# Two-sample grams in one piece behind all of layer 1, with shared PSUM banks

**Profiler page.** One profiled execution on the slowest core, in us unless ns is written; L12 is line 12 of the kernel. 1 busy time (PEld: TensorE's weight loads), 2 busy tenths in 40 slices (PEclk: granted clock), 3 DMA queues, 4 the chain that ended last, 5 costly groups with the idle time before them and its releaser, 6 DMA issues.

```text
span 464.7 us, 14937 instructions
## 1 busy us (share of the span) xinstructions
PE 396.0 (85%) x6484; PEld 358.0 (77%) x6484; DVE 207.7 (45%) x444; ACT 145.4 (31%) x268; POOL 332.8 (72%) x324
## 2 busy tenths in 40 slices
PE   0586577949999799979999779997899899997998
PEld 0575566949889788879879768887788888897877
DVE  2398424735146444455146443375144553373020
ACT  1355310523215221433215221353114431353123
POOL 5888777777777777777777777777777777777200
PEclk9989879988999899997999899999899999999999
DMA  7999733332333641243333441254323542231000
GB/s 136 238 247 226 211 101 79 91 93 65 93 75 70 95 91 55 69 100 76 91 73 68 96 92 50 77 88 88 84 54 70 98 94 68 75 68 52 25 4 1
DMA packets 31250, 42.17 MB, mean 91 GB/s; under 512 B 11028, under 2 KB 24092, under 8 KB 31224
## 3 DMA queue, kind: packets, MB, share of 16 engines
q1 hardware_dynamic: 18888, 20.64, 22.9%
q0 software_dynamic: 10240, 20.99, 17.0%
q10 hardware_dynamic: 2096, 0.17, 0.4%
HBM read 41.77 MB, written 0.01 MB: 90 GB/s over the span
## 4 chain that ended last, share of the span: by engine, by line
POOL 44%; PE 36%; issue 13%; DMA 6%; POOLq 0%; DVE 0%; ACT 0%; DVEq 0%
POOL gathered L227 44%; PE sel_ps L258 11%; PE mlp_ps L302 8%; PE gram_ps L279 6%; DMA gathered<-table,tile_ids 6%; PE rows_ps L241 3%; PE mlp_ps L308 3%; PE mlp_ps L383 2%; PE mlp_ps L392 1%; PE mlp_ps L287 1%; PE mlp_ps L296 1%; DMA tile_ids<-ids 0%; POOLq L73 0%; DVE pairs L586 0%; POOLq L224 0%
## 5 line engine op out<-in xcount | busy, mean ns | idle before, releaser
L227 POOL DMA_INDIRECT gathered<-table,tile_ids x320 | 332.6, 1040 | 100.4 <-issue 95.4
L258 PE MATMUL sel_ps<-onehot,table_hi 125*128 125x256 f32 x768 | 201.4, 299 | 20.2 <-DVE table_lo L600 17.2
L576 DVE TENSOR_SCALAR onehot<-id_rows,row_no 128x512 fp32r<-128x512 int32 x384 | 163.7, 489 | 97.4 <-PE sel_ps L258 88.6
L258 PE MATMUL sel_ps<-onehot,table_lo 125*128 125x256 f32 x768 | 196.6, 293 | 0.0
L258 PEld LDWEIGHTS sel_ps<-onehot,table_hi 125*128 125x128 f32 x768 | 156.0, 203 | 20.8 <-DVE table_lo L600 17.2
L258 PEld LDWEIGHTS sel_ps<-onehot,table_lo 125*128 125x128 f32 x768 | 155.7, 203 | 0.0
L439 ACT ACTIVATE rows_T<-sel_ps 128x256 f32<-128x256 f32 x96 | 60.3, 644 | 111.4 <-PE sel_ps L258 95.7
L241 PE MATMUL rows_ps<-ident,gathered 128*128 128x128 f32 x320 | 50.0, 289 | 41.4 <-DMA gathered<-table,tile_ids 41.4
L586 DVE STREAM_TRANSPOSE pairs<-gram_ps 128x1024 f32<-128x1024 f32 x16 | 20.0, 1250 | 127.0 <-PE gram_ps L279 104.4
L241 PEld LDWEIGHTS rows_ps<-ident,gathered 128*128 128x128 f32 x320 | 36.8, 145 | 48.6 <-issue 28.7
L427 ACT ACTIVATE rows_T<-rows_ps 128x512 f32<-128x512 f32 x80 | 46.7, 604 | 58.1 <-PE rows_ps L241 55.0
(11 more groups left out here) (23 smaller groups left out, 82.0 us busy)
## 6 DMA issues: line engine op xcount, KB each, us to landing
id_rows<-ids_selected SPq DMA_DIRECT2D x48, 256.0 KB
gathered<-table,tile_ids POOLq DMA_INDIRECT x320, 2.7
pairs<-tables_selected SPq DMA_DIRECT2D x6, 448.0 KB
x<-tables_selected SPq DMA_DIRECT2D x6, 448.0 KB
w_sb<-w SPq DMA_DIRECT2D x1, 1024.0 KB, 12.8
w_sb<-w SPq DMA_DIRECT2D x1, 512.0 KB, 6.6
pairs<-tables_selected SPq DMA_DIRECT2D x6, 52.0 KB
x<-tables_selected SPq DMA_DIRECT2D x6, 52.0 KB
```

Source lines behind the costliest of these rows:

```text
L227: nc.gpsimd.indirect_dma_start(gathered[:, t, g, :], None, tables_gathered[g], bass.IndirectOffsetOnAxis(ap=slot_id, axis=0)).then_inc(chu ...
L258: last_op = nc.tensor.matmul(sel_ps[:, e, 0, :], part[0:SEL_P, 2 * u + e, k, :], onehot[0:SEL_P, h, kk, e, :], start=(k == 0 and part is t ...
L576: last_op = nc.vector.tensor_scalar(onehot[:, h, kk, :, :].rearrange("p e s -> p (e s)"), id_rows[:, slot, :, :].rearrange("p e s -> p (e ...
```

**Old kernel.**

| | before |
|---|---|
| median of 3 runs | 467.35 us |
| the profiled execution's own time | 466.81 us |
| its span in the trace | 464.7 us |
| PE busy (TensorE matmul) | 396.0 us, 85% |
| PEld busy (TensorE weight load) | 358.0 us, 77% |
| POOL busy (GpSimd) | 332.8 us, 72% |
| DVE busy (VectorE) | 207.7 us, 45% |
| ACT busy (ScalarE) | 145.4 us, 31% |
| POOL, L227 gathers | x320, 332.6 us, 1040 ns each |
| PE, L279 grams | x4096, 53.6 us |
| DVE, L586 transposes | x16, 20.0 us, 1250 ns each |
| mean granted TensorE clock | 0.96 of full speed |

**Task.**

```python
e = jnp.stack([tbl_f[ids[:, f]] for f in range(32)], axis=1)      # (2048, 32, 128)
z = jnp.einsum('bfd,bgd->bfg', e, e)[:, iu, ju]                   # pairs f < g: 496
h = jnp.concatenate([z, dense_ctx], axis=1)                       # (2048, 512)
h = jnp.maximum(h @ W_top1 + b_top1, 0.0)                         # 512 x 512
h = jnp.maximum(h @ W_top2 + b_top2, 0.0)                         # 512 x 256
y = h @ W_top3                                                    # 256 x 1
```

**Change tried.**

- A gram matmul takes two samples at once: 64 columns against 64, which gives a 64x64 block with the two wanted 32x32 grams on its diagonal. 64 matmuls for a tile instead of 128. Samples are laid out four by four, so the load of `dense` is split in four and `move_x0` puts the columns back in order.
- DVE reads the wanted quarters with four transposes of 32 partitions for a tile, where one of 128 partitions did it. The last pair keeps 32x32 grams and one transpose.
- All of layer 1 runs ahead of the first tile's grams, which are one piece. Layer 2 runs right behind the last chunk, then the next step's unit 0 of the selection, then layer 3, then the second tile's grams in one piece.
- The PSUM banks of turned chunks and of the layers are now the same two (`work_ps`), with waits to match; the selection's results alternate between two banks, and ACT moves both tables of a unit with one instruction.
- The order of turns and selections within a step shifts: chunk 1 before unit 1, the two turns of the pairs behind chunks 2 and 5, chunk 6 behind unit 4.

```diff
-        rows_ps = psum("rows_ps", [P, 2, CHUNK, P])
+
         sel_ps = psum("sel_ps", [P, 2, 2, PAIR])
-        gram_ps = psum("gram_ps", [P, P // 4, N_FEAT])
-        mlp_ps = psum("mlp_ps", [P, 2, 2, PAIR])
-
-        def turned_ps(t):
-
-            return mlp_ps[:, 1 - t, :, :].rearrange("p a (b s) -> p (a b) s", s=P)
+        gram_ps = psum("gram_ps", [P, 4 * 16 * N_FEAT])
+        work_ps = psum("work_ps", [P, 2, CHUNK, P])
+
+        chunk_bank = [0, 1, 0, 0, 1, 0, 0, 1, 0, 1]
+        pairs_bank = [1, 1]
+
+        def layer_ps(bank, n):
+            return work_ps[:, bank, 2 * n:2 * n + 2, :].rearrange("p a s -> p (a s)")
+
+        def doubles():
+            return gram_ps[:, :].rearrange("p (s a g) -> p s a g", a=2, g=N_FEAT)
+
+        def singles(t):
+            return gram_ps[:, t * P * N_FEAT // 4:(t + 1) * P * N_FEAT // 4].rearrange("p (s g) -> p s g", g=N_FEAT)
...
             def gram_part(t, first, n):
...
                 for s in range(first, first + n):
-                    for j in range(4):
-                        rows = rows_T[:, t, j * (P // 4) + s, :]
-                        last_op = nc.tensor.matmul(gram_ps[32 * j:32 * j + 32, s, :], rows, rows,
+                    for j in range(2):
+                        rows = rows_T[:, t, 4 * s + 2 * j:4 * s + 2 * j + 2, :].rearrange("p a g -> p (a g)")
+                        last_op = nc.tensor.matmul(gram_ps[64 * j:64 * j + 64, 64 * s:64 * s + 64], rows, rows,
                                                    start=True, stop=True)
                 return last_op
 
-            def turn_pairs(i, o, t):
+            def gram_singles(t):
+
+                for s in range(P // 4):
+                    for j in range(4):
+                        rows = rows_T[:, t, 4 * s + j, :]
+                        last_op = nc.tensor.matmul(singles(t)[32 * j:32 * j + 32, s, :], rows, rows,
+                                                   start=True, stop=True)
+                last_op.then_inc(gram_done, 1)
...
             def selects(i, o):
                 turn(i, o, 0)
-                turn_pairs(i, o - 1, 0)
+                turn(i, o, 1)
                 select(i, o, 1)
-                turn(i, o, 1)
                 turn(i, o, 2)
+                pe.wait_ge(chunk_moved, at(i, o, 2 * NC, 2))
+                turn_pairs(i, o - 1, 0, pairs_bank[0])
                 select(i, o, 2)
-                turn_pairs(i, o - 1, 1)
                 turn(i, o, 3)
                 turn(i, o, 4)
                 select(i, o, 3)
                 turn(i, o, 5)
+                pe.wait_ge(chunk_moved, at(i, o, 2 * NC, 5))
+                turn_pairs(i, o - 1, 1, pairs_bank[1])
+                select(i, o, 4)
                 turn(i, o, 6)
-                select(i, o, 4)
                 turn(i, o, 7)
                 select(i, o, 5)
                 turn(i, o, 8)
...
             with pe.Fori(0, n_pairs - 2) as i:
                 selects(i, 1)
-                gram0_layer1(i, 1)
+                layer1_first(i, 1)
+                layer1_second(i, 1)
+                gram_waits(i, 1, 0)
+                gram_part(0, 0, 32).then_inc(gram_done, 1)
                 turn(i, 1, 9)
+                layer2(i, 0)
                 select(i, 2, 0)
-                gram1_layer2(i, 1)
                 layer3(i, 0)
+                gram_waits(i, 1, 1)
+                gram_part(1, 0, 32).then_inc(gram_done, 1)
...
             selects(0, last)
-            gram0_layer1(0, last)
+            layer1_first(0, last)
+            layer1_second(0, last)
+            gram_waits(0, last, 0, both=True)
+            gram_singles(0)
             turn(0, last, 9)
-            gram1_layer2(0, last)
-            turn_pairs(0, last, 0)
+            layer2(0, last - 1)
+            gram_waits(0, last, 1, both=True)
+            gram_singles(1)
             layer3(0, last - 1)
+            turn_pairs(0, last, 0, 0)
             pe.wait_ge(y_ready, last)
-            turn_pairs(0, last, 1)
+            turn_pairs(0, last, 1, 1)
...
+                    for q in range(4):
+                        quadrant = slice(32 * q, 32 * q + 32)
+                        last_op = nc.vector.transpose(pairs[quadrant, t, :, :],
+                                                      doubles()[quadrant, :, q % 2, :].rearrange("p s g -> p g s"))
+                    last_op.then_inc(gram_read, 1)
```

More of the change, by code:

```diff
@@ L236, in turn @@
                 pe.wait_ge(chunk_in[t][c], at(i, o, 16 * n, 16 * n))
-                if not (known_first(i, o) and cc < 2):
-                    pe.wait_ge(chunk_moved, at(i, o, 2 * NC, cc - 1))
+                if cc == 0 and not known_first(i, o):
+                    pass
+                elif cc == 1 and not known_first(i, o):
+                    pe.wait_ge(sel_moved, at(i, o, UNITS, 1))
+                elif cc in (3, 6, 8):
+                    pe.wait_ge(chunk_moved, at(i, o, 2 * NC, {3: 3, 6: 6, 8: 7}[cc]))
+                elif cc == 2:
+                    pe.wait_ge(chunk_moved, at(i, o, 2 * NC, 1))
+                elif cc == 5:
+                    pe.wait_ge(chunk_moved, at(i, o, 2 * NC, 4))
+                elif known_first(i, o) and cc > 1:
+                    pe.wait_ge(chunk_moved, {4: 2, 7: 5, 9: 8}[cc])
+                elif cc in (4, 7):
+                    pe.wait_ge(x0_ready, at(i, o - 1, 2, {4: 1, 7: 2}[cc]))
+                elif cc == 9:
+                    pe.wait_ge(x1_ready, at(i, o - 1, 2, 1))
                 for g in range(n):
-                    last_op = nc.tensor.transpose(rows_ps[:, cc % 2, g, :], gathered[:, t, first + g, :],
+                    last_op = nc.tensor.transpose(work_ps[:, chunk_bank[cc], g, :], gathered[:, t, first + g, :],
                                                   ident[:, :])
@@ L248, in select @@
                     pe.wait_ge(onehot_ready, at(i, o, 2 * UNITS, 2 * u + h + 1))
+                    if h == 0 and u >= 2:
+                        pe.wait_ge(sel_moved, at(i, o, UNITS, u - 1))
+                    elif h == 0 and not known_first(i, o):
+                        pe.wait_ge(sel_moved, at(i, o - 1, UNITS, UNITS + u - 1))
                     for e in range(2):
[L250 to L254, removed]
                         for kk in range(K_HALF):
@@ L257, in select, with gram_waits @@
                             for part in (table_hi, table_lo):
-                                last_op = nc.tensor.matmul(sel_ps[:, e, 0, :], part[0:SEL_P, 2 * u + e, k, :],
+                                last_op = nc.tensor.matmul(sel_ps[:, u % 2, e, :], part[0:SEL_P, 2 * u + e, k, :],
                                                            onehot[0:SEL_P, h, kk, e, :],
[L260 to L267, removed]
+                                                           start=(e == 0 and k == 0 and part is table_hi),
+                                                           stop=(e == 1 and k == SEL_K - 1 and part is table_lo))
+                    last_op.then_inc(onehot_used, 1)
+            def gram_waits(i, o, t, both=False):
                 pe.wait_ge(chunk_moved, at(i, o, 2 * NC, NC * (t + 1)))
-                pe.wait_ge(sel_moved, at(i, o, N_SEL, N_SEL))
-                if not (known_first(i, o) and t == 0):
+                pe.wait_ge(sel_moved, at(i, o, UNITS, UNITS))
+                if not (known_first(i, o) and t == 0) and not (both and t == 1):
                     pe.wait_ge(gram_read, at(i, o, 2, t))
@@ L295, in layer3, with layer1, layer2 @@
                 for k in range(K3):
-                    last_op = nc.tensor.matmul(mlp_ps[0:1, 0, 0, :], w3_sb[:, k:k + 1], x2[:, k, :],
+                    last_op = nc.tensor.matmul(layer_ps(1, 0)[0:1, :], w3_sb[:, k:k + 1], x2[:, k, :],
                                                start=(k == 0), stop=(k == K3 - 1))
                 last_op.then_inc(y_done, 1)
[L300 to L310, removed]
+            def layer1(i, o, m):
+                for n in range(2):
+                    for k in range(K1):
+                        first = (2 * m + n) * P
+                        last_op = nc.tensor.matmul(layer_ps(1 - m, n), w1_sb[:, k, first:first + P],
+                                                   x0[:, k, :], start=(k == 0), stop=(k == K1 - 1))
+                last_op.then_inc(x1_done, 1)
+            def layer2(i, o):
+                pe.wait_ge(x1_ready, at(i, o, 2, 2))
+                for n in range(K3):
+                    for k in range(K2):
+                        last_op = nc.tensor.matmul(layer_ps(0, n), w2_sb[:, k, n * P:(n + 1) * P],
+                                                   x1[:, k, :], start=(k == 0), stop=(k == K2 - 1))
+                last_op.then_inc(x2_done, 1)
             def selects(i, o):
                 turn(i, o, 0)
-                turn_pairs(i, o - 1, 0)
+                turn(i, o, 1)
                 select(i, o, 1)
-                turn(i, o, 1)
                 turn(i, o, 2)
```

(60 more changed lines are left out.)

47 lines of the change are left out of this document (18 added, 29 removed).

**Effect.** The kernel now needs 0.76% more time.

The kernel became slower: 471.69 us, median of 16 runs (467.01 to 473.38), against 467.63 us (466.00 to 469.67) in 16 runs of the kernel before. The ratio is 1.0076, interval 1.0052 to 1.0101; it is worked out from the single executions and is not the quotient of the two medians, which would be 1.0087. So 2.5 us of the 6.7 us between the two spans (464.7 and 471.4 us) are scatter between executions.

A forecast was written before the change was run, and what follows sets the result against it. POOL, issuing 320 gathers (428.0 us with gaps), was taken to bound the kernel, with PE's gain lost in waiting. Sum: 467.35 - 0.4 (tail switches) = 466.9 us, range 464.0 to 469.5.

The forecast's parts named there:

- the tail's term in the sum: Tail: grams stay 32x32; layer 1 in one piece saves perhaps four switches, 0.1 us each, so -0.4 us.
- The gain on PE turns into a longer wait for gathers: Main loop: POOL's course stays, so time saved on PE only lengthens its wait for gathers, 41.4 us before.
- the 1 us allowed: PE: the cost of a tile's grams, by pairs of samples, was taken as unchanged within 1 us.
- where 1 us was forecast: Loop: the transpose behind the second tile's grams can hold the compare for unit 2 up by about 1 us a pair.
- the slack: Loop: PE waits about 5 us a pair for gathers; all added delays were said to be under that.
- POOL's course stays: Loop: POOL's gathers and gaps, 428.0 us together, stay as they were; a transpose doesn't slow a gather.
- a delay in the loop as its way: Strongest slower case: transposes and shared banks delay PE 1 us beyond its slack in 7 pairs, near 474 us; chance 0.15.
- The tail was counted as 34.8 us: Tail: behind the last chunk the first tile's grams need, 34.8 us of PE, ACT and DVE in turn are left.

**Why the prediction was wrong.**

Forecast were 466.9 us (464.0 to 469.5) and most likely no difference; measured were 471.69 us, 0.76% slower (interval 0.52% to 1.01%).

**The main cause is the tail: behind the last gathers the 128 grams of a tile in one piece stop PE for 1 to 2 us.** It accounts for about half of the loss. In the trace of the changed kernel PE stands still for 1.91 us in the middle of the first block, with nothing to wait for that the wait views show, and then runs layer 2 at a mean granted clock of 0.72, in 5.08 us instead of 3.75. Putting only the last pair's alternating order back shortened the tail (here from the start of the last gather to the end) from 34.8 to 32.8 us, left no gap, and brought the time from 471.69 to 470.33 us. Putting only the one-piece order into the unchanged kernel opened gaps of 2.01 and 1.04 us, and cost 0.40% (1.9 us; interval 0.17% to 0.63%). A third pair of kernels, both with one transpose in the loop, differs by 472.38 - 469.53 = 2.85 us for the same edit. By ratios the three say 0.28%, 0.40% and 0.48%; the first alone is not clear of noise. The mean, 0.39%, is 1.8 us or half of the 0.76%. The fall of the clock is the less certain part: of the five gaps of over 1 us in three such tails, it followed one.

**The step that failed: the tail's term in the sum, "layer 1 in one piece saves perhaps four switches, 0.1 us each", -0.4 us; the runs showed about +1.8 us.** The saving was real (0.86 us up to the end of the first block, without the gap), but a long run of short matmuls was priced like short ones. The trace before the change had the counterexample. In its first pair each tile's grams already ran in one piece, and PE stopped there too (start us, us, operation, idle before):

```profile
72.27 0.32 PE L279 MATMUL gram_ps<-rows_T 128*32 128x32 f32 x12 [1.32 <-issue]
...
81.15 0.64 PE L279 MATMUL gram_ps<-rows_T 128*32 128x32 f32 x50 [1.10 <-issue]
```

Gaps of 1.32 and 1.10 us, late in blocks of 256 records. The tail before the change, where pieces were 32 and 64 grams, had one gap of 0.24 us.

What PE lacks in these gaps the wait views do not name, but the DMA packets of the same traces point to its instructions. One DMA queue (q8, of the kind "instruction") moves packets of 16384 bytes. Against it, the gaps of the tails in one piece and of the first pair before the change (all times in us):

| kernel | PE stands still | packet starts | packet landed | PE resumes after landing |
|---|---|---|---|---|
| the changed kernel | 443.17 to 445.08 | 442.71 | 443.67 | 1.41 |
| the kernel before, its tail in one piece | 438.58 to 440.59 | 438.22 | 439.18 | 1.41 |
| the same, second block | 446.97 to 448.01 | 445.43 | 446.63 | 1.38 |
| the changed kernel, one transpose in the loop | 445.22 to 447.30 | 444.65 | 445.98 | 1.32 |
| the same, second block | 453.67 to 455.27 | 452.41 | 453.79 | 1.48 |
| the kernel before, first pair | 70.95 to 72.27 | 69.58 | 70.76 | 1.51 |
| the same, second block | 80.04 to 81.15 | 78.79 | 79.72 | 1.43 |

The ten traces hold 15 gaps of 1.04 to 3.42 us inside blocks of grams that no wait explains. In all 15, and in the three small ones (0.16 to 0.24 us) too, PE resumed 1.32 to 1.63 us after such a packet had landed, however long the gap was. So PE ran out of instructions, as far as traces can show it. What each packet holds no row says, most packets have no gap behind them, and no run changed the supply alone. It fits that in the tails these packets start no less than 3.4 us apart, while a block of 256 records took PE only 1.56 + 1.02 = 2.6 us. It also fits that the gap comes behind 160 to 163 records in all three tails whose first block is one piece, and that the new grams of the loop, with half as many instructions, show no such gap: 13 of the 14 blocks of 64 took 3.95 us, one 5.0 us, all without one.

**"The gain on PE turns into a longer wait for gathers": wrong in sign.** PE did gain on layer 1 in one piece (7.07 us in the tail against 1.89 + 3 x 1.99 = 7.86 us in four), but not as a whole: it was busy for 405.1 us where it was for 396.0. A tile's grams went from 3.35 to 4.0 us, within the 1 us allowed; the transposes held PE up for about 2 us a pair, through one-hot matrices that came late, where 1 us was forecast (14.9 us in all; with one transpose a tile 2.6 us, once); PE's wait for gathers fell from 41.4 to 22.1 us. That it was not more than the slack was right: POOL waited 1.8 us for PE, as before.

**"POOL's course stays": right in kind, with a remainder.** Four transposes do not slow the gathers under them. In the changed kernel (DVE, then POOL; start us, us, operation):

```profile
301.16 5.02 DVE L631 STREAM_TRANSPOSE pairs<-gram_ps 32x1024 f32<-32x1024 f32 x4 [3.17 <-PE gram_ps L308]
...
307.40 3.31 DVE L614 TENSOR_SCALAR onehot<-id_rows,row_no 128x512 fp32r<-128x512 int32 x8 [0.33 <-issue]
```

```profile
302.16 0.94 POOL L240 DMA_INDIRECT gathered<-table,tile_ids  x1 [0.30 <-issue]
303.41 0.94 POOL L240 DMA_INDIRECT gathered<-table,tile_ids  x1 [0.30 <-issue]
304.65 0.95 POOL L240 DMA_INDIRECT gathered<-table,tile_ids  x1 [0.30 <-issue]
...
308.40 1.25 POOL L240 DMA_INDIRECT gathered<-table,tile_ids  x1 [0.30 <-issue]
309.95 1.19 POOL L240 DMA_INDIRECT gathered<-table,tile_ids  x1 [0.30 <-issue]
```

Under the transposes a gather takes 0.94 us, under the compares 1.25 and 1.19 us. From the 41st gather on, the 110 gathers with more than half of their time under compares took 22.2 us more than 0.94 us each, against 111 and 20.0 us before; the 56 under transposes took 0.2 us more in all. The Trainium skill, "SBUF — State Buffer", section "SBUF: two separate sides", says that while DVE runs an operation in a 2-port mode, GpSimd is locked out and cannot write the descriptors of its DMAs. The longer gathers under the compares, which read and write SBUF, agree (1.25 us against 0.94), but in which mode the compares ran no row shows. For a transpose out of PSUM the section has no word; here it cost the gathers nothing. The sum of the gathers is 336.9 us in this trace but 333.6 and 333.3 us in two kernels with the same loop, so most of its 4.3 us over the 332.6 us of before are scatter.

**What is left.** Two smaller shares have a size, but not one clear of the scatter. In the tail x0's move took 1.07 us, with its columns put back in order, against 0.60 us, and y's copy stands behind it; three kernels with these moves and without gaps have tails of 32.4 to 32.8 us, three with the old ones 32.2 to 32.5 us, on average 0.3 us less. The transposes in the loop: 0.17% by taking them away, 0.16% by putting them into the unchanged kernel, nothing (-0.03%) where the gaps stood in the tail; on average 0.10% or 0.5 us. The four loads of the dense values cost nothing that shows in medians (467.95 against 468.03 us). Of 0.76%, about 0.2% (1 us) stays open: the order in the loop, the shared banks and the wider grams were not tried apart. That something is there is clear of noise: with the tail in pieces and one transpose a tile in the loop the kernel was still 0.31% over before (interval 0.14% to 0.49%). The traces, one for each kernel, point to the first pair sooner than to the loop, but do not show it: in the five kernels with the changed order the first 40 gathers took 47.8 to 51.0 us (49.3 on average) and the other 280 took 284.8 to 287.3 us (285.7), in the five with the old order 46.4 to 49.7 us (48.0) and 283.7 to 287.1 us (285.4).

**Where the range failed.** The chance of slower was 0.15, with a delay in the loop as its way, and the upper bound left only 2.2 us above the time before. The tail was counted as 34.8 us (from the landing of the last chunk but one) that can only shrink. It is the one part where nothing hides a microsecond of PE, and its order was changed.

**What to carry to other kernels.**

When a stage that is hidden behind another engine is reordered, price its copy in the tail by itself, from tail rows. Before you merge many short matmuls into one block, look in the trace for a block of that length that is already there, and for idle time put down to "issue" inside it; where there is some, look at what the DMA queue of the kind "instruction" does at that time. Alternating them with longer matmuls kept PE running here. A transpose split by partitions costs each piece the full time (1.25 us for 32 partitions as for 128), which cost about 0.1% in a loop with slack, within the scatter, and 10.7 us where it stood in the last pair.

**What the runs showed of the hardware.**

- In the tail PE stood still for 1.04 to 2.08 us inside blocks of 128 grams of 32 columns (two records each), behind 160 to 163 records in three first blocks, with no wait that the wait views show; in pieces of 32 grams between matmuls of 256 columns it did not, and in pieces of 64 for 0.24 us at most.
- In all 15 such gaps of over 1 us in the ten traces PE resumed 1.32 to 1.63 us after a packet of 16384 bytes had landed on the DMA queue q8, of the kind "instruction".
- A gap of 1.91 us was followed by a granted clock of 0.72 on average over 6 us, between its levels of 1.2 and 2.4 GHz; gaps of 2.01 and 1.04 us in one other kernel and of 2.08 and 1.60 us in a third were followed by 1.00.
- With four transposes for each tile of the last pair too, PE's waits of 2.89 and 4.42 us there were followed by 0.74 over 10 us, in which 7.31 us of layer 1 became 9.49 us.
- 64-column grams, two side by side, took PE 4.0 us for 128 samples, and 32-column ones, four side by side, 3.35 us: half the instructions, but not less time.
